# Gelu, the product with the shares and the token copy on two units at a time, in a new order of the work

## The chip, the cores and the metric

The kernel runs on all 8 cores of one Trainium2 chip, each on its own part of the data, with nothing exchanged between them. The time is the device time of the slowest core, in microseconds. Each core has the tensor engine (PE), the vector engine (DVE), the scalar engine (ACT), GpSimd (POOL) and the queue of SyncE (SP), which here issues all transfers. Each engine takes its own instructions strictly in order; semaphores order them between engines.

## The reference, cut to what matters

The input is 32 images of 64 channels and 56x56 pixels. A first block normalises over the channels, pools the image to five grids (16, 11, 8, 6 and 4 cells a side), adds a depthwise 3x3 convolution and a layer norm to each, lets the 256 cells of the 16x16 grid attend to the 237 others with 8 heads, and adds the result, resized to 56x56, to the image. A second block takes every pixel as a token:

```
t = t + moe(layernorm(t))         # 64 channels per token
  logits = tokens @ router.T                       # 8 experts
  the two largest probabilities, scaled to sum 1   # shares
  out = tokens + sum_e share_e * (gelu(tokens @ w1[e] + b1[e]) @ w2[e] + b2[e])
```

All eight experts are computed for every token; a share of zero drops the six that are not chosen.

## The kernel before, in words

A core has four images, as two pairs (the two images of a pair lie on the two halves of the 128 partitions). An image has 7 **chunks** of 448 pixels, so a core has 14 chunks. The first stage (normalising, pooling, convolutions, attention) fills somewhat less than the first half of the span. After it comes the expert stage, which walks over the 14 chunks.

For a chunk the expert stage does, with the names of the steps as they stand in the order lists:

- PE `resize` and DVE `attention` add the attention's result to the pixels; PE `centre2` takes the mean away and computes the router's logits, in two PSUM banks;
- ACT `square2`, DVE `ssq2` (sums of squares, and a copy of the logits out of PSUM), POOL `scale`, DVE `scale_tokens`, ACT `high` and POOL `low` make the normalised tokens in a high and a low part; PE `back` turns them round and ACT `tokens` copies them to SBUF, one instruction per image of the pair;
- DVE `top` (parts 0 to 5) picks the two largest logits, POOL `gap`, ACT `tanh` and `pair` and POOL `expert_shares` make the shares, PE `rows` turns them round, ACT `shares` copies them out, and SP writes them to DRAM (`store`) and reads them back four times, each copy spread over 64 partitions (`spread`), as the weights of the four expert pairs;
- the experts themselves: a **unit** is one of 4 expert pairs for one of the 2 images, so a chunk has 8 units. PE `first` (L1244) does the first layer of a unit in one PSUM bank, two matmuls w1h and w1l; ACT `gelu` (L1329) works in place in that bank; DVE `weigh` (L1418) multiplies it with the spread shares into SBUF; PE `second` (L1272) adds the second layer of the two units of an expert pair into the sum bank P_Y, which PE `open` starts with the tokens and the biases; DVE `y` (L1430) adds the sum to the pixels and SP `out` stores them.

The first layers go round four banks (P_Z = 1, 2, 6, 7): unit u waits until unit u-4 has been weighed. `second` waits for its units' `weigh`, `weigh` for its `gelu` and, with the first unit of a pair, for the `spread` of that pair. A spread waits until the same slot was weighed two chunks earlier.

The order of each engine's work is written out by hand: a list per engine (ORDER_PE, ORDER_ACT, ORDER_DVE, ORDER_POOL, ORDER_SP at L136 to L249) covers the first stage and the first chunks, and a short list (BODY_... at L251 to L271) is then repeated once a chunk, with the chunk's number counted up (`repeated`, L1495). In the body before, PE has two runs of second layers in a chunk, each of two expert pairs.

## Time and profile before

| | us |
|---|---|
| two runs | 276.76 and 274.0, median 275.38 |
| profiled execution | 279.14 |
| its span on the slowest core (3) | 277.3; the other cores 266.9 to 275.3 |
| PE busy on core 3 | 239.4 (86%) |
| PE weight load busy | 168.7 (61%) |
| DVE busy | 192.6 (69%) |
| ACT busy | 169.3 (61%) |
| POOL busy | 113.7 (41%) |

Busy time is the time in which an instruction of the engine was under way. Matmuls overlap each other, so the start-to-start distance of two of them is what one costs when they follow without a wait. The profile was taken on core 3, in an execution that took 279.14 us, 3.76 us more than the median of the two timed runs.

### The profile page before, as it was taken

Reading aid. Unit: us, or ns where it says so; the run is one execution under the profiler, and the core shown is the slowest. Engines: PE = TensorE matmul, PEld = TensorE weight load, DVE = VectorE, ACT = ScalarE, POOL = GpSimd, SP = SyncE. Lnnn points to the kernel's source line nnn. Section 1 sums busy time; section 2 is a strip of 40 time slices with the busy share of each in tenths; the row PEclk is TensorE's granted clock in tenths of the full one; section 3 lists DMA queues with packets and bytes.
Section 4 is the critical chain, followed back from the end, with each engine's and each line's share of the span. In section 5 each row is a group of like instructions: output and inputs, shape, how many; then the busy total and the mean of one; then the engine's idle time right before and its main releaser. Section 6 shows DMA issues by size and latency. Waiting matters only on the chain.

```text
span 277.3 us, 4765 instructions; the slowest of 8 cores (266.9 to 277.3 us)
## 1 busy us (share of the span) xinstructions
PE 239.4 (86%) x1380; PEld 168.7 (61%) x1380; DVE 192.6 (69%) x478; ACT 169.3 (61%) x388; POOL 113.7 (41%) x228
## 2 busy tenths in 40 slices
PE   4669377687997888879989999699999999999995
PEld 4659275565654766446647666557756757756551
DVE  0624494669836766467788968669889889889664
ACT  1513785372577235488766676467767777767852
POOL 6003269028401102546474554445545545545300
PEclk9968957985589655699999999799999999999999
DMA  6999300000000000026677174756755674674682
GB/s 147 250 326 334 98 0 1 2 0 1 0 2 0 2 0 1 1 45 226 175 183 266 43 263 73 232 170 212 258 179 195 232 222 148 240 240 157 226 272 84
DMA packets 16065, 38.16 MB, mean 138 GB/s; under 512 B 3028, under 2 KB 7988, under 8 KB 15800
## 3 DMA queue, kind: packets, MB, share of 16 engines
q1 hardware_dynamic: 16040, 37.86, 44.1%
q8 instruction: 12, 0.20, 0.3%
q14 instruction: 13, 0.11, 0.1%
HBM read 34.20 MB, written 3.65 MB: 136 GB/s over the span
## 4 chain that ended last, share of the span: by engine, by line
PE 34%; POOL 17%; issue 15%; DVE 13%; DMA 11%; ACT 7%; SPq 2%; DVEq 0%; POOLq 0%; ACTq 0%
POOL rstd L1443 5%; DMA early<-rows 5%; PE ps L601 4%; DMA poolm<-in_k_pool 4%; PE ps L1255 4%; POOL uts L1450 4%; DVE negmax L1088 3%; PE ps L703 3%; DVE early L977 3%; PE ps L1277 3%; PE ps L530 3%; PE ps L1202 2%; PE ps L576 2%; PE ps L537 2%; PE ps L767 2%
## 5 line engine op out<-in xcount | busy, mean ns | idle before, releaser
L1333 ACT ACTIVATE ps<-ps,b 128x448 f32<-128x448 f32 x112 | 63.1, 602 | 6.6 <-PE ps L1255 6.5
L1255 PE MATMUL ps<-us,w1h 128*128 128x448 f32 x112 | 45.2, 403 | 4.7 <-DVE prob L1426 3.8
L1277 PE MATMUL ps<-prob,w 128*64 128x448 f32 x224 | 48.8, 552 | 0.0
L1255 PE MATMUL ps<-us,w1l 128*128 128x448 f32 x112 | 41.3, 369 | 0.0
L1426 DVE TENSOR_TENSOR prob<-ps,prob 128x448 f32<-128x448 f32 x56 | 33.0, 616 | 5.8 <-ACT ps L1333 4.1
L1426 DVE TENSOR_TENSOR prob<-ps,early 128x448 f32<-128x448 f32 x56 | 33.0, 615 | 5.8 <-DMA early<-rows 4.1
L1255 PEld LDWEIGHTS ps<-us,w1h 128*128 128x128 f32 x112 | 21.3, 190 | 21.1 <-issue 19.6
L576 PE MATMUL ps<-center,xp 128*112 128x128 f32 x112 | 20.8, 357 | 13.8 <-DVE xn L1040 10.3
L576 PEld LDWEIGHTS ps<-center,xp 128*112 128x112 f32 x112 | 18.8, 245 | 14.8 <-issue 11.1
L1450 POOL TENSOR_TENSOR uts<-sq,uts 112x512 fp32r<-112x512 f32 x14 | 18.3, 1309 | 21.7 <-ACT uts L1306 21.7
L1277 PEld LDWEIGHTS ps<-prob,w 128*64 128x64 f32 x224 | 14.6, 136 | 18.8 <-issue 15.1
L892 ACT ACTIVATE prob<-ps 119x512 f32<-119x512 f32 (+1 forms) x32 | 17.5, 595 | 13.0 <-PE ps L537 12.9
L1088 DVE TENSOR_REDUCE negmax<-ps 128x2 f32<-128x474 f32 x32 | 19.5, 643 | 6.2 <-PE ps L530 6.1
L1443 POOL TENSOR_TENSOR rstd<-varr,misc 112x8 f32<-112x8 f32 x14 | 23.1, 1650 | 1.1
L1326 ACT ACTIVATE us<-ps 128x448 fp32r<-128x448 f32 x28 | 13.8, 541 | 15.1 <-PE ps L1240 15.1
L1255 PEld LDWEIGHTS ps<-us,w1l 128*128 128x128 f32 x112 | 21.4, 191 | 1.1
L1161 POOL TENSOR_TENSOR early<-early,planes 128x256 f32<-128x256 f32 x16 | 12.6, 790 | 21.4 <-ACT planes L1019 20.4
L530 PE MATMUL ps<-qk 32*128 32x238 f32 x64 | 16.6, 418 | 5.1 <-DVE negmax L1088 4.0
L1202 PEld LDWEIGHTS ps<-center,xp 128*112 128x112 f32 x112 | 15.1, 185 | 8.1 <-DVE xp L1352 5.3
L1032 DVE TENSOR_REDUCE ssq<-sq 112x8 f32<-112x512 f32 x14 | 9.4, 680 | 14.4 <-ACT sq L792 14.4
L1202 PE MATMUL ps<-center,xp 128*112 128x144 f32 x112 | 18.1, 307 | 0.7 <-DVE xp L1352 0.7
L601 PEld LDWEIGHTS ps<-poolm,xn 112*128 112x128 f32 x112 | 15.8, 220 | 4.3 <-DMA poolm<-in_k_pool 2.8
(134 smaller groups left out, 446.6 us busy)
## 6 DMA issues: line engine op xcount, KB each, us to landing
early<-rows SPq DMA_DIRECT2D x28, 448.0 KB, 5.5
prob<-rows SPq DMA_DIRECT2D x28, 448.0 KB, 5.9
xp<-in_x SPq DMA_DIRECT2D x14, 224.0 KB, 9.0
out_x<-xp SPq DMA_DIRECT2D x14, 224.0 KB, 2.1
prob<-in_k_resize SPq DMA_DIRECT2D x1, 1792.0 KB, 11.9
poolm<-in_k_pool SPq DMA_DIRECT2D x1, 1015.0 KB, 12.0
den<-parts_rows SPq DMA_DIRECT2D x4, 128.0 KB, 5.6
rows<-exact SPq DMA_DIRECT2D x28, 14.0 KB
```

The lines of the kernel that those rows point to most:

```text
L530: return nc.tensor.matmul(bank(score_bank(p, b, n), 128, NKE, 256 * g), qk[r, p, b, g, 128 * qt:128 * qt + 128], qk[r, p, b, g, NQ:NTE], s ...
L576: i = pe.matmul(bank(P_TOK[n % DEEP], TILE, 128, 128 * j), xp[:, p, at:at + TILE], center[:, 0:128], start=True, stop=True)
L601: i = pe.matmul(place.rearrange("p (a r) -> p a r", a=2)[:, :, 0:length], xn[:, (CHUNKS * p + k) % DEEP, 128 * j:128 * j + 128], poolm[:, ...
L892: act.activation(prob[0:n, b, u, a, :, :].rearrange("p g q -> p (g q)"), bank(exp_bank(p, b, m), n, 2 * NQ), ACT.Exp, scale=SCALE).then_in ...
L1088: dve.tensor_reduce(negmax[:, b, qt, row:row + 2], src, AX_X, ALU.max, negate=True).then_inc(max_ready, 1)
L1202: i = pe.matmul(bank((P_FA, P_FB)[j // 2], TILE, 144, 144 * (j % 2)), xp[:, p, at:at + TILE], center[:, :], start=True, stop=True)
L1255: i = pe.matmul(bank(P_Z[u % 4], 128, CHUNK), w[:, 128 * e:128 * e + 128], us[:, c % RING, b, :], start=(w is w1h), stop=(w is w1l))
L1277: pe.matmul(ps[C * b:C * b + C, P_Y, 0:CHUNK], w2[:, e, :], hidc[:, u % HIDC, :], start=False, stop=(e == EPAIRS - 1), skip_group_check=Tr ...
L1333: act.activation(z, z, ACT.Gelu, bias=b1[:, u // 2:u // 2 + 1]).then_inc(hid_ready, 1)
L1426: dve.tensor_tensor(hidc[:, u % HIDC, :], bank(P_Z[u % 4], 128, CHUNK), weights[c % 2][:, u, :], ALU.mult).then_inc(hidc_ready, 1)
L1443: pool.tensor_tensor(rstd2[:, :], varr[:, :], misc[0:TILE, M_NEGHALF:M_NEGHALF + G], ALU.pow).then_inc(rstd2_ready, 1)
L1450: pool.tensor_tensor(uts[:, :, :, C:2 * C].rearrange("p j b c -> p (j b) c"), ut[:, :, :, :].rearrange("p j b c -> p (j b) c"), uts[:, :, ...
```

## The change

1. `gelu` works on both units of an expert pair in one instruction, 128 partitions x 2 banks x 448, over the banks 1 and 2 or 6 and 7. It waits for both units' first layers.
2. `weigh` does the same on DVE. PE's first layer of either unit of pair e waits until pair e-2 has been weighed; `second` has one wait for the pair instead of one per unit. `spread` counts pairs.
3. `tokens` copies both images in one instruction, after both are turned round.
4. The copy of the logits goes from DVE (`ssq2`) to an ACT step of its own, `logit`.
5. All ten order lists are new. The entry lists cover up to a chunk more than before on ACT.

The core of it:

```diff
+        def hidden(e):
+            first = P_Z[2 * (e % 2)]
+            return ps[:, first:first + 2, 0:CHUNK]
-        def gelu(c, u):
+        def gelu(c, e):
             act = nc.scalar
-            after(act, z_ready, UNITS * c + u + 1)
-            z = bank(P_Z[u % 4], 128, CHUNK)
-            act.activation(z, z, ACT.Gelu, bias=b1[:, u // 2:u // 2 + 1]).then_inc(hid_ready, 1)
+            after(act, z_ready, UNITS * c + 2 * e + 2)
+            z = hidden(e)
+            act.activation(z, z, ACT.Gelu, bias=b1[:, e:e + 1]).then_inc(hid_ready, 1)
...
-        def weigh(c, u):
+        def weigh(c, e):
...
-            after(dve, w2_done, UNITS * c + u - HIDC + 1)
-            dve.tensor_tensor(hidc[:, u % HIDC, :], bank(P_Z[u % 4], 128, CHUNK), weights[c % 2][:, u, :],
+            after(dve, w2_done, UNITS * c + 2 * e + 2 - HIDC)
+            at = 2 * e % HIDC
+            dve.tensor_tensor(hidc[:, at:at + 2, :], hidden(e), weights[c % 2][:, 2 * e:2 * e + 2, :],
                               ALU.mult).then_inc(hidc_ready, 1)
...
         def first_layer(c, u):
-            after(pe, hidc_ready, UNITS * c + u - 3)
+            after(pe, hidc_ready, EPAIRS * c + u // 2 - 1)
         def second_layer(c, e):
+            after(pe, hidc_ready, EPAIRS * c + e + 1)
             for b in range(2):
                 u = 2 * e + b
-                after(pe, hidc_ready, UNITS * c + u + 1)
...
-        def tokens_out(c, b):
+        def tokens_out(c):
-            after(act, utr_ready, 2 * c + b + 1)
-            act.activation(us[:, c % RING, b, :], bank((P_FA, P_FB)[b], 128, CHUNK), ACT.Copy).then_inc(us_ready, 1)
+            after(act, utr_ready, 2 * c + 2)
+            act.activation(us[:, c % RING, :, :], ps[:, P_FA:P_FA + 2, 0:CHUNK], ACT.Copy).then_inc(us_ready, 2)
...
+        def logits_out(c):
+            act = nc.scalar
+            after(act, cen_ready, c + 1)
+            after(act, top_steps, ROUTE_STEPS * (c - 1) + 6)
+            act.activation(logit[:, :, :].rearrange("p (a j b) e -> p a j (b e)", a=2, j=2),
+                           centred()[:, :, :, 128:144], ACT.Copy).then_inc(logit_ready, 1)
```

The repeated lists of PE, ACT and DVE:

```diff
 BODY_PE = [
-    ("second", 1, 3), ("centre2", 4), ("first", 2, 2), ("first", 2, 3), ("first", 2, 4), ("rows", 3), ("open", 2),
-    ("first", 2, 5), ("first", 2, 6), ("resize", 5), ("first", 2, 7), ("second", 2, 0), ("second", 2, 1),
-    ("first", 3, 0), ("first", 3, 1), ("back", 4), ("second", 2, 2),
+    ("first", 2, 3), ("open", 2), ("rows", 3), ("first", 2, 4), ("first", 2, 5), ("second", 2, 0), ("first", 2, 6),
+    ("first", 2, 7), ("second", 2, 1), ("resize", 5), ("first", 3, 0), ("first", 3, 1), ("back", 4), ("second", 2, 2),
+    ("second", 2, 3), ("centre2", 5), ("first", 3, 2),
 ]
 BODY_ACT = [
-    ("square2", 3), ("gelu", 1, 2), ("gelu", 1, 3), ("shares", 2), ("gelu", 1, 4), ("gelu", 1, 5), ("high", 3),
-    ("gelu", 1, 6), ("gelu", 1, 7), ("tokens", 3, 0), ("tokens", 3, 1), ("tanh", 3), ("pair", 3), ("gelu", 2, 0),
-    ("gelu", 2, 1),
+    ("square2", 4), ("logit", 4), ("gelu", 2, 1), ("shares", 3), ("gelu", 2, 2), ("high", 4), ("gelu", 2, 3),
+    ("gelu", 3, 0), ("tanh", 4), ("pair", 4), ("tokens", 4),
 ]
 BODY_DVE = [
-    ("split_attention", 5), ("y", 1), ("weigh", 2, 0), ("weigh", 2, 1), ("ssq2", 4), ("weigh", 2, 2), ("top", 4, 0),
-    ("weigh", 2, 3), ("top", 4, 1), ("scale_tokens", 4, 0), ("scale_tokens", 4, 1), ("weigh", 2, 4), ("top", 4, 2),
-    ("weigh", 2, 5), ("weigh", 2, 6), ("top", 4, 3), ("top", 4, 4), ("top", 4, 5), ("weigh", 2, 7), ("attention", 5),
+    ("weigh", 1, 1), ("scale_tokens", 3, 0), ("scale_tokens", 3, 1), ("top", 3, 2), ("weigh", 1, 2), ("top", 3, 3),
+    ("top", 3, 4), ("top", 3, 5), ("weigh", 1, 3), ("attention", 4), ("split_attention", 5), ("y", 1),
+    ("weigh", 2, 0), ("ssq2", 4), ("top", 4, 0), ("top", 4, 1),
 ]
```

In the entry lists, the places of which the prediction speaks. PE, at the start, then where the first grid is normalised, and at the first expert chunk:

```diff
-    ("normalize", 0, 0), ("normalize", 0, 1), ("center", 0, 6), ("normalize", 0, 2), ("normalize", 0, 3),
+    ("normalize", 0, 0), ("center", 0, 6), ("normalize", 0, 1), ("normalize", 0, 2), ("normalize", 0, 3),
...
-    ... ("normalize", 1, 0), ("center", 1, 6), ("gcen", 0), ("normalize", 1, 1), ("gvar", 0), ...
+    ... ("normalize", 1, 3), ("center", 1, 5), ("gcen", 0), ("gvar", 0), ("normalize", 1, 4), ("center", 1, 6), ...
...
-    ("pv", 1, 1, 1), ("first", 0, 0), ("back", 1), ("first", 0, 1), ("first", 0, 2), ("first", 0, 3), ("centre2", 2),
-    ("first", 0, 4), ("second", 0, 0), ("rows", 1), ("first", 0, 5), ("first", 0, 6), ("second", 0, 1), ("resize", 3),
-    ("first", 0, 7), ("second", 0, 2), ("first", 1, 0), ("back", 2), ("first", 1, 1), ("first", 1, 2), ("centre2", 3),
-    ("first", 1, 3), ("second", 0, 3), ...
+    ("resize", 2), ("first", 0, 0), ("first", 0, 1), ("back", 1), ("first", 0, 2), ("first", 0, 3), ("centre2", 2),
+    ("rows", 1), ("open", 0), ("first", 0, 4), ("first", 0, 5), ("resize", 3), ("first", 0, 6), ("first", 0, 7),
+    ("second", 0, 0), ("second", 0, 1), ("first", 1, 0), ("first", 1, 1), ("first", 1, 2), ("back", 2),
+    ("second", 0, 2), ("second", 0, 3), ...
```

ACT at the first expert chunk, POOL around the attention of the second pair (`onorm`), and the repeated list of SP:

```diff
-    ("gelu_table", 0, 0), ("high", 1), ("osum", 1, 1), ("gelu", 0, 0), ("tokens", 1, 0), ("tanh", 1),
+    ("shares", 0), ("high", 1), ("osum", 1, 1), ("gelu_table", 0, 0), ("tanh", 1), ("pair", 1), ("tokens", 1),
+    ("gelu", 0, 0), ...
...
-    ... ("expert_shares", 2), ("scale", 3), ("onorm", 1, 0), ("onorm", 1, 1), ("low", 3), ...
+    ... ("expert_shares", 2), ("onorm", 1, 0), ("onorm", 1, 1), [then the body: ("scale", 3), ("low", 3), ...]
...
 BODY_SP = [
-    ("spread", 4, 2), ("spread", 4, 3), ("store", 5), ("out", 3), ("spread", 5, 0), ("spread", 5, 1),
+    ("spread", 3, 2), ("out", 1), ("spread", 3, 3), ("store", 4), ("spread", 4, 0), ("spread", 4, 1),
 ]
```

## Rows read from the trace of the kernel before

**Rows 1.** The page, part 4: the chain that ended last, share of the span by engine

```profile
PE 34%; POOL 17%; issue 15%; DVE 13%; DMA 11%; ACT 7%; SPq 2%; DVEq 0%; POOLq 0%; ACTq 0%
```

**Rows 2.** Windows: busy us (x instructions), granted clock, DMA share; two stretches of the stage

```profile
core 3: us, PE busy (x) PEld busy (x) DVE busy (x) ACT busy (x) POOL busy (x), PEclk, DMA share, GB/s
...
160.00:180.00 20.00, 17.65 (x89) 11.89 (x86) 14.57 (x42) 12.60 (x30) 9.79 (x23) 0.92 0.68 190
...
180.00:200.00 20.00, 20.00 (x113) 13.55 (x113) 16.54 (x45) 14.39 (x32) 9.86 (x24) 0.99 0.68 221
```

**Rows 3.** Timeline of PE, one chunk: start, us, engine, line, operation, tiles, count

```profile
197.65 0.46 PE L1255 MATMUL ps<-us,w1h 128*128 128x448 f32 x1
...
201.32 0.37 PE L1255 MATMUL ps<-us,w1h 128*128 128x448 f32 x1
201.53 0.36 PE L1255 MATMUL ps<-us,w1l 128*128 128x448 f32 x1
201.82 1.72 PE L1277 MATMUL ps<-prob,w 128*64 128x448 f32 x8
...
203.78 0.37 PE L1255 MATMUL ps<-us,w1l 128*128 128x448 f32 x1
...
206.91 1.23 PE L1202 MATMUL ps<-center,xp 128*112 128x144 f32 x8
207.89 0.46 PE L1255 MATMUL ps<-us,w1h 128*128 128x448 f32 x1
...
209.41 0.55 PE L1213 MATMUL ps<-eye,share 112*128 112x112 f32 x4
...
210.43 0.37 PE L1255 MATMUL ps<-us,w1h 128*128 128x448 f32 x1
```

**Rows 4.** Timeline of PE, a second-layer piece that stands alone

```profile
132.99 0.36 PE L1255 MATMUL ps<-us,w1l 128*128 128x448 f32 x1
133.28 0.97 PE L1277 MATMUL ps<-prob,w 128*64 128x448 f32 x4
...
134.49 0.37 PE L1255 MATMUL ps<-us,w1l 128*128 128x448 f32 x1
```

**Rows 5.** The page, part 5: groups by line, count | busy us, mean ns | idle before

```profile
L1333 ACT ACTIVATE ps<-ps,b 128x448 f32<-128x448 f32 x112 | 63.1, 602 | 6.6 <-PE ps L1255 6.5
...
L1426 DVE TENSOR_TENSOR prob<-ps,early 128x448 f32<-128x448 f32 x56 | 33.0, 615 | 5.8 <-DMA early<-rows 4.1
...
L1088 DVE TENSOR_REDUCE negmax<-ps 128x2 f32<-128x474 f32 x32 | 19.5, 643 | 6.2 <-PE ps L530 6.1
...
L1032 DVE TENSOR_REDUCE ssq<-sq 112x8 f32<-112x512 f32 x14 | 9.4, 680 | 14.4 <-ACT sq L792 14.4
```

**Rows 6.** Timeline of DVE, same chunk as Rows 3

```profile
204.46 0.23 DVE L1374 TENSOR_TENSOR pick<-pick,misc 112x64 f32<-112x64 f32 x1
...
207.06 0.62 DVE L1434 TENSOR_TENSOR xp<-ps,xp 128x448 f32<-128x448 f32 x1 [0.79 <-PE ps L1277]
208.16 1.15 DVE L1426 TENSOR_TENSOR prob<-ps,prob 128x448 f32<-128x448 f32 x2 [0.48 <-DMA prob<-rows]
209.23 0.67 DVE L1394 TENSOR_REDUCE ssq<-sq 112x8 f32<-112x512 f32 x1
209.82 0.21 DVE L1396 COPY logit<-ps 112x64 f32<-112x64 f32 x1
```

**Rows 7.** Timelines of POOL and of PE in the first stage

```profile
41.63 2.78 POOL L1161 TENSOR_TENSOR early<-early,planes 128x256 f32<-128x256 f32 x3 [0.58 <-ACT planes L1019]
...
45.69 1.76 PE L616 MATMUL ps<-early,center 128*128 128x493 f32 x2
```

**Rows 8.** Timeline of PE: its longest wait in the expert stage

```profile
176.55 0.45 PE L1255 MATMUL ps<-us,w1h 128*128 128x448 f32 x1 [2.35 <-DVE prob L1426]
```

**Rows 9.** Timeline of PE: the last second layer

```profile
270.87 3.23 PE L1277 MATMUL ps<-prob,w 128*64 128x448 f32 x16
```

More of the change, by code:

```diff
@@ L160 @@
-    ("first", 0, 7), ("second", 0, 2), ("first", 1, 0), ("back", 2), ("first", 1, 1), ("first", 1, 2), ("centre2", 3),
-    ("first", 1, 3), ("second", 0, 3), ("first", 1, 4), ("first", 1, 5), ("rows", 2), ("first", 1, 6), ("open", 1),
-    ("second", 1, 0), ("second", 1, 1), ("first", 1, 7), ("first", 2, 0), ("oproj", 1), ("back", 3), ("resize", 4),
-    ("first", 2, 1), ("first", 2, 2), ("first", 2, 3), ("centre2", 4), ("second", 1, 2), ("second", 1, 3),
-    ("first", 2, 4), ("rows", 3), ("open", 2), ("first", 2, 5), ("first", 2, 6), ("resize", 5), ("second", 2, 0),
@@ L165 @@
-    ("second", 2, 1), ("first", 2, 7), ("first", 3, 0), ("first", 3, 1), ("back", 4), ("second", 2, 2),
-    ("second", 2, 3), ("centre2", 5), ("first", 3, 2), ("first", 3, 3), ("first", 3, 4), ("first", 3, 5), ("rows", 4),
-    ("open", 3), ("second", 3, 0), ("second", 3, 1), ("first", 3, 6), ("first", 3, 7), ("resize", 6), ("first", 4, 0),
-    ("first", 4, 1), ("back", 5), ("second", 3, 2),
+    ("score", 1, 0, 4), ("sel", 1, 1), ("score", 1, 0, 5), ("score", 1, 0, 6), ("score", 1, 0, 7), ("score", 1, 1, 0),
@@ new lines @@
+    ("rows", 2), ("open", 1), ("first", 1, 6), ("first", 1, 7), ("second", 1, 0), ("second", 1, 1), ("second", 1, 2),
+    ("first", 2, 0), ("first", 2, 1), ("oproj", 1), ("back", 3), ("resize", 4), ("first", 2, 2), ("first", 2, 3),
+    ("centre2", 4), ("second", 1, 3), ("first", 2, 4), ("first", 2, 5), ("rows", 3), ("first", 2, 6), ("first", 2, 7),
+    ("open", 2), ("second", 2, 0), ("second", 2, 1), ("second", 2, 2), ("first", 3, 0), ("first", 3, 1), ("back", 4),
+    ("resize", 5), ("second", 2, 3), ("centre2", 5), ("first", 3, 2), ("first", 3, 3), ("open", 3), ("first", 3, 4),
@@ L169 @@
+    ("rows", 4), ("first", 3, 5), ("second", 3, 0), ("second", 3, 1), ("resize", 6), ("first", 3, 6), ("first", 3, 7),
+    ("first", 4, 0), ("first", 4, 1), ("back", 5), ("second", 3, 2), ("second", 3, 3), ("centre2", 6),
+    ("first", 4, 2),
 ]
 ORDER_ACT = [
-    ("sq", 0, 0), ("stat", 0, 0), ("sq", 0, 1), ("sq", 0, 2), ("stat", 0, 1), ("stat", 0, 2), ("sq", 0, 3),
-    ("sq", 0, 4), ("sq", 0, 5), ("stat", 0, 3), ("sq", 0, 6), ("stat", 0, 4), ("stat", 0, 5), ("sq", 1, 0),
-    ("stat", 0, 6), ("evac", 0), ("small_plane", 0, 0), ("plane", 0, 0), ("stat", 1, 0), ("small_plane", 0, 1),
@@ new lines @@
+    ("prob", 1, 1, 4), ("square2", 1), ("prob", 1, 1, 5), ("logit", 1), ("prob", 1, 1, 6), ("prob", 1, 1, 7),
+    ("shares", 0), ("high", 1), ("osum", 1, 1), ("gelu_table", 0, 0), ("tanh", 1), ("pair", 1), ("tokens", 1),
+    ("gelu", 0, 0), ("gelu", 0, 1), ("square2", 2), ("shares", 1), ("logit", 2), ("gelu", 0, 2), ("gelu", 0, 3),
+    ("high", 2), ("gelu", 1, 0), ("tokens", 2), ("tanh", 2), ("pair", 2), ("gelu", 1, 1), ("logit", 3),
+    ("square2", 3), ("gelu", 1, 2), ("shares", 2), ("gelu", 1, 3), ("high", 3), ("gelu", 2, 0), ("tokens", 3),
@@ L197 @@
+    ("tanh", 3), ("pair", 3), ("gelu", 2, 1), ("logit", 4), ("square2", 4), ("gelu", 2, 2), ("shares", 3),
+    ("gelu", 2, 3), ("high", 4), ("gelu", 3, 0), ("tokens", 4), ("tanh", 4), ("pair", 4), ("square2", 5),
+    ("logit", 5), ("gelu", 3, 1), ("shares", 4), ("gelu", 3, 2), ("high", 5), ("gelu", 3, 3), ("tanh", 5),
+    ("tokens", 5), ("pair", 5), ("gelu", 4, 0),
 ]
 ORDER_DVE = [
-    ("ssq", 0, 0), ("ssq", 0, 1), ("xn", 0, 0), ("xn", 0, 1), ("ssq", 0, 2), ("xn", 0, 2), ("ssq", 0, 3),
-    ("ssq", 0, 4), ("xn", 0, 3), ("ssq", 0, 5), ("xn", 0, 4), ("xn", 0, 5), ("ssq", 0, 6), ("xn", 0, 6),
@@ L240 @@
[L240 removed]
+    ("expert_shares", 1), ("scale", 2), ("low", 2), ("gap", 2), ("expert_shares", 2), ("onorm", 1, 0),
+    ("onorm", 1, 1),
 ]
 ORDER_SP = [
[L243 to L244 removed]
+    ("store", 0), ("spread", 0, 0), ("sums_out", 1), ("spread", 0, 1), ("spread", 0, 2), ("sums_in", 1),
@@ L908, in stage1_act @@
                 elif s[0] == "tokens":
[L909 removed]
+                    tokens_out(s[1])
                 elif s[0] == "tanh":
```

163 lines of the change are left out of this document (76 added, 87 removed).

## The prediction, made before the change was run

> **What bounds the kernel now.** I read the chain of waits first [rows 1]: PE carries 34% of it, POOL 17% and DVE 13%, so no engine owns the span, and the stages have to be read one by one. The windows [rows 2] split the expert stage. From 180 to 200 us PE is busy for all 20.00 us at a granted clock of 0.99, while DVE has 16.54 and ACT 14.39; from 160 to 180 us PE has only 17.65, at 0.92. Busy time of overlapping matmuls proves little, so I take the start-to-start distances from the timeline of one chunk [rows 3]. The chunk runs from 197.65 to 207.89, both the first unit behind `centre2`: 10.24 us. Inside it matmuls of 448 columns start 0.21 us apart (201.32, 201.53), and nearly every instruction starts where the one in front lets it. There is no wait in that chunk that a faster ACT or DVE could remove. **In its steady part the expert stage is as long as PE's own list of work**, and the change takes no matmul off that list.
>
> What is left to win is elsewhere: the first stage, which is bound by latency, and waits such as the one of 2.35 us at 176.55, where a first layer stood behind a `weigh` [rows 8].
>
> **The change part by part.**
>
> *Two units in one Gelu.* One unit costs 602 ns on average [rows 5]. No row shows 896 columns; the pair costs between 0.60 us, if the second half were free, and 1.20, twice the row. I take about 1.0, nearer to twice, since the columns have to be streamed either way. ACT has 5.6 us of idle time in 20 [rows 2], and PE's list covers both ends; if that cover were gone, ACT would save at most 4 x 0.2 = 0.8 us a chunk. Copying the tokens in one instruction is the same at a smaller scale, and costs nothing for the same reason.
>
> *Two units in one `weigh`.* One costs 615 ns, two back to back 1.15 us [rows 5, 6]. For the slope I use two reductions on DVE, 643 ns at 474 elements and 680 at 512 [rows 5]: 37 / 38 = 0.97 ns an element, so 448 more cost 0.44 and the pair 1.05. The ends are 0.62 and 1.23. Four pairs save 4 x 0.10 = 0.4 us of DVE a chunk. The logits' copy takes another 0.21 off DVE [rows 6] and puts about as much on ACT. Together 0.6 us of DVE a chunk, all beside PE's work, so I count it as nothing. Its cover is PE's 10.24; without it, it would be worth 14 x 0.6 = 8.5 us (rival B).
>
> *The price of the pair is latency.* Two units' first layers, one Gelu and one `weigh` must now all be through before two banks come free, where it was one of each. PE's list has room for that if DVE's order holds. Let T be the end of the last second layer of a chunk, where `centre2` starts (206.91). DVE takes `y` from T + 0.15 (207.06), then a pair's `weigh`, `ssq2`, four steps of `top` and the next `weigh`: 0.15 + 0.62 + 1.05 + 0.67 + 4 x 0.23 + 1.05 = 4.5 us [rows 6]. In the new list PE has until then `centre2` 0.98 (206.91 to 207.89), two units about 0.9, `rows` and `open` 1.02 (209.41 to 210.43), two units 0.9 and one second layer 0.9, so 4.7 us, before the unit that needs this `weigh`. **The margin is 0.2 us.** I count no loss here, and price it as rival C. What waits behind a late `weigh` is the whole of PE's list.
>
> *The order of the second layers.* This is the one edit that touches PE's list. Between two first layers a run of two expert pairs takes 201.53 to 203.78 = 2.25 us [rows 3]; a run of one takes 132.99 to 134.49 = 1.50 [rows 4]. Two runs of one cost 3.00, less the two first-layer distances of 0.21 that are counted twice, 2.58: 0.34 more than one run of two. The body before has two runs a chunk; the new one has three, since pairs 0 and 1 are parted by two first layers. One of the parted runs is followed by `resize`, which has a start of its own to pay before too, so I take 0.30; the ends are 0 (PE has slack I don't see) and 0.34. The body covers chunks 4 to 13, so ten runs more; in chunk 0 the entry list has two fewer (four lone pieces become two runs). Net 8 x 0.30 = **+2.4 us**, on the path.
>
> *The first stage.* In the old list `gcen` of the first pair stands behind `center` of (1, 6) and starts at 45.69; POOL's last sum for it is done at 41.63 + 2.78 = 44.41 [rows 7]. In the new list it stands ahead of that step, so up to 1.3 us are to be had, and the pooling of the second pair, which moved ahead, is out of the way of the first scores. Against it, `center` (0, 6) now stands in front of the second pooling step, where it waits for a normalised tile that `normalize` (0, 1) used to cover: about 0.7 us. The rest of the lists is reshuffled by a place or two. Ends -4 and +2; I take **-1.0**.
>
> *The entry.* ACT's first Gelu moves behind the table load, `tanh`, `pair` and `tokens`; the resize of chunk 2 and `open` move out of the way of the first unit; POOL's `scale` of chunk 3 moves behind `onorm`. These are a microsecond each, in both directions: 0, ends -1.5 and +2.
>
> *Transfers.* `store` and `spread` keep their distance to the `weigh` that uses them; no queue is moved past another but `out`, one place, which waits for a `y` that is long done. A late spread still stops PE: `weigh` stood 0.48 us for one at 208.16 [rows 6], and PE's 2.35 [rows 8] ended with a `weigh` too. 0, ends -2 and +2.
>
> *The end.* The last chunk's four second layers run in one block of 3.23 us from 270.87 [rows 9]. In the new list two of them stand between the last units, so up to 1.6 us are hidden; the last pair's Gelu and `weigh` are each 0.4 longer than a unit's. I take **-0.4**, ends -1.2 and +0.6.
>
> The sum is 2.4 - 1.0 - 0.4 = +1.0 us, against the profiled execution's 279.14: 280.1. That execution stands 3.76 us above the median of the two runs, 275.38, and its wait of 2.35 us is part of that. For the median the sum gives **276.4 us**. About 2% (5.5 us: below 269.9 or above 280.9) is what a measurement of this kernel can tell from no change.
>
> **The rivals.**
>
> A, the forecast: PE's list bounds, plus a little; 276.4, with its own range of 272.5 to 280. Chance 0.50.
>
> B: PE is not what bounds the chunk, and the freed time on DVE and ACT shortens it. For it: DVE at 16.54 of 20 is close behind, POOL is in the chain with 17% [rows 1], and the weight loads fill only 13.55 of 20 us [rows 2]. Against it: the 0.21 us between starts, without a gap. It would give 276.4 - 2.4 (no price for runs) - 8.5 = 265.5 at the most and about 268 if three quarters of it come. Chance 0.10. The Trainium skill, Perfetto Trace Analysis, Identifying the Most-Contended Engine, speaks for this rival: it holds matmul busy time to be a bad measure of how near PE is to its limit and wants the share of weight loads instead, which in that window is 68%. By that rule PE would have a third of its time to spare and the sum would be B's; by the row of starts it has none, and I follow the row.
>
> C, slower: `weigh` of the second expert pair is late in each chunk, and PE stands before the third pair's next unit. It decides as soon as DVE's 4.5 us exceed PE's 4.7 less a handover, that is if the pair's `weigh` costs 1.15 or more instead of 1.05, or if the spread for the first pair lands later than `y`. If the pair costs twice a single, 1.23, the path grows by 2 x 0.18 to 4.9, and with a handover of 0.1 each chunk loses 0.3; with a Gelu of 1.2 behind `square2` and `logit` 0.5. Over 12 chunks that is 6 us: 282.4. Against it: nothing in the old rows is that tight, and a lost 0.3 lets the rest of DVE's list catch up. Chance 0.20.
>
> D: the new first stage pays more than I found, both image pairs gaining what `gcen` shows, -4 instead of -1: about 272.5, and below 269.9 only where a spread's wait goes as well. For it: the stage is latency-bound, and any order that starts one chain earlier carries through. Against it: DVE's and PE's work in it is the same. Chance 0.20.
>
> **How the numbers follow.** The predicted time is A's, 276.4. Over 2% faster: B's 0.10 and a quarter of D's, 0.05, so 0.15. Over 2% slower: three quarters of C's, 0.15, and 0.03 of A's upper end, so 0.18. Within: 0.67. The range runs from 270 to 283: it leaves out B (0.10), a little of D, and C where it costs more than 6 us (0.07).
>
> **What would show it.** In the new profile the steady chunk, from the unit behind `centre2` to the next, should last 10.5 us, with lone second layers of 0.9 in it and no wait on PE; DVE's share of a 20 us window should fall from 16.5 to about 15.5. `gelu` should read near 1.0 us and `weigh` near 1.05. `gcen` should start about 1 us earlier. If the chunk is below 10.2, B holds and the starts misled me; if PE shows waits on `weigh` in each chunk, C does. What would make the prediction wrong altogether is a first stage moved by more than 4 us either way, since no row shows the new order.

## The result: slower by 2.9%

| | before | changed |
|---|---|---|
| median, us | 277.16 (10 runs, 274.0 to 280.18) | 285.63 (11 runs, 282.15 to 287.13) |
| ratio | 1 | 1.029, 95% interval 1.0221 to 1.036 |
| profiled execution, us | 279.14 | 284.66 |
| spans of the cores in it, us | 266.9 to 277.3 | 271.8 to 282.5 |

Medians are of all runs; a ratio compares undisturbed runs alone, on the same chip. 2.9% of 277 is 8.0 us; the two profiled executions differ by 5.5. The forecast was 276.4, no change.

The page of the changed kernel, busy time by engine and the groups that the change touches (line, engine, operation, tiles, count, then busy us, mean ns, idle before and its releaser):

```profile
PE 250.4 (89%) x1380; PEld 173.2 (61%) x1380; DVE 192.8 (68%) x408; ACT 163.5 (58%) x332; POOL 112.1 (40%) x228
...
L1337 ACT ACTIVATE ps<-ps,b 128x896 f32<-128x896 f32 x56 | 54.7, 978 | 29.9 <-PE ps L1254 28.9
...
L1436 DVE TENSOR_TENSOR prob<-ps,prob 128x896 f32<-128x896 f32 x28 | 30.4, 1085 | 7.2 <-ACT ps L1337 4.2
L1436 DVE TENSOR_TENSOR prob<-ps,early 128x896 f32<-128x896 f32 x28 | 30.3, 1084 | 7.2 <-ACT ps L1337 6.0
```

A pair's Gelu takes 978 ns where two units took 2 x 602, a pair's product 1085 ns where two took 2 x 615 [rows 5]. So the merged instructions are indeed cheaper. PE still has its 1380 matmuls, but is busy 250.4 us instead of 239.4. (The page of the changed kernel is of core 4, with a mean granted clock of 0.866, that of before of core 3, with 0.889.)

**A steady chunk.** PE's timeline in the changed kernel, core 4 (start, us, engine, line, operation, tiles, count):

```profile
200.08 0.46 PE L1254 MATMUL ps<-us,w1h 128*128 128x448 f32 x1
...
202.91 0.97 PE L1276 MATMUL ps<-prob,w 128*64 128x448 f32 x4
203.81 0.47 PE L1254 MATMUL ps<-us,w1h 128*128 128x448 f32 x1
...
204.82 0.97 PE L1276 MATMUL ps<-prob,w 128*64 128x448 f32 x4
205.72 0.67 PE L1227 MATMUL ps<-resize,osplit 128*128 128x448 f32 x2
...
207.90 1.72 PE L1276 MATMUL ps<-prob,w 128*64 128x448 f32 x8
209.63 1.21 PE L1201 MATMUL ps<-center,xp 128*112 128x144 f32 x8
210.58 0.46 PE L1254 MATMUL ps<-us,w1h 128*128 128x448 f32 x1
```

From the first unit behind `centre2` to the next it is 210.58 - 200.08 = 10.50 us, where [rows 3] had 10.24. The three runs of second layers stand at 202.91, 204.82 and 207.90; no line has a wait. The same distances repeat on every core.

**The first stage.** PE, DVE and POOL of the changed kernel on core 0, three timelines of the same stretch:

```profile
38.58 1.06 PE L571 MATMUL ps<-center,xp 128*112 128x128 f32 x8
43.37 1.98 PE L611 MATMUL ps<-early,center 128*128 128x493 f32 x2 [3.73 <-DVE early L974]
```

```profile
37.74 1.05 DVE L1065 TENSOR_REDUCE early<-small_planes 128x52 f32<-128x468 f32 x1 [0.18 <-ACT small_planes L1016]
38.69 4.58 DVE L974 SCALAR_TENSOR_TENSOR early<-early,convw 128x121 f32<-128x121 f32 x4
43.19 0.67 DVE L1029 TENSOR_REDUCE ssq<-sq 112x8 f32<-112x512 f32 x1
```

```profile
37.75 2.27 POOL L1160 TENSOR_TENSOR early<-early,planes 128x256 f32<-128x256 f32 x3
39.97 3.22 POOL L1173 CAST resize<-prob 128x3584 fp32r<-128x3584 f32 x1
```

PE waits 3.73 us before `gcen`, the first group centring, and what it waits for is four convolution taps on DVE that last 4.58 us. (A tap is one of the nine places of the 3x3 convolution; a step `conv` does one tap in two instructions, for the grids of 121 and 64 cells, and these are the last two steps.) They end at 43.27, just behind POOL's conversion of the resize table (`resize_made`), 39.97 + 3.22 = 43.19. Taken singly, the first three of the four take 0.63, 0.27 and 0.71 us, and the last nearly all the rest:

```profile
40.08 3.18 DVE L974 SCALAR_TENSOR_TENSOR early<-early,convw 128x64 f32<-128x64 f32 x1
```

The same form took 0.27 us at 39.25. On each of the eight cores this last instruction starts 0.11 to 0.12 us behind the conversion, lasts 3.18 or 3.19 and ends 0.08 behind it. Before, on core 0, the last two instructions took 0.52 us at 38.77, POOL's conversion began at 41.41 behind two short ones, and `gcen` at 40.97, without a wait:

```profile
38.77 0.52 DVE L977 SCALAR_TENSOR_TENSOR early<-early,convw 128x121 f32<-128x121 f32 x2
```

```profile
40.97 0.99 PE L616 MATMUL ps<-early,center 128*128 128x493 f32 x2
```

**Where the time lies.** Starts of the units on PE, mean of the eight cores of the two profiled executions: the first unit of the expert stage at 122.3 before and 122.4 after, its first three chunks 33.5 and 36.1 us, the next ten 103.0 and 103.7, the last chunk from its first unit to the end of the span 13.1 and 14.6. That is 4.9 us longer for the mean core. The first stage is level only in this mean. On the three cores of before whose granted clock stays at 0.87 or more from 38 to 46 and from 46 to 58 us (0, 2, 4) the first unit starts at 118.5 to 119.2; the other five fall to 0.75 or less in one of the two stretches and start it at 122.7 to 126.0. In the changed kernel no core stays up: each has 0.78 or less between 46 and 58 us, and the first units start at 119.5 to 126.0. The ten chunks lose only 0.7 although a steady one is 0.26 longer, because before had stray waits in them, as that of [rows 8].

### The profile page after: what moved, and what is told of

Its sections match the earlier page's. It is cut to its first block, busy times and chain, and to the rows that moved or that the text cites. A ratio compares the mean times of both kernels' runs of the same rounds, so it can differ in the third digit from the quotient of the medians.

```text
span 282.5 us, 4614 instructions; the slowest of 8 cores (271.8 to 282.5 us)
## 1 busy us (share of the span) xinstructions
PE 250.4 (89%) x1380; PEld 173.2 (61%) x1380; DVE 192.8 (68%) x408; ACT 163.5 (58%) x332; POOL 112.1 (40%) x228
## 3 DMA queue, kind: packets, MB, share of 16 engines
q1 hardware_dynamic: 16040, 37.86, 44.4%
## 4 chain that ended last, share of the span: by engine, by line
PE 40%; POOL 17%; issue 15%; DVE 13%; DMA 7%; ACT 6%; SPq 1%; POOLq 0%; DVEq 0%; ACTq 0%
PE ps L596 7%; PE ps L1254 6%; PE ps L1276 6%; POOL rstd L1453 5%; DMA poolm<-in_k_pool 4%; POOL uts L1460 4%; DVE negmax L1085 4%; PE ps L571 4%; PE ps L525 2%; DMA sums<-sums_rows 2%; PE ps L698 2%; PE ps L1201 2%; DVE prob L1436 2%; POOL share L1498 2%; POOL pick L1480 2%
## 5 line engine op out<-in xcount | busy, mean ns | idle before, releaser
L1337 ACT ACTIVATE ps<-ps,b 128x896 f32<-128x896 f32 x56 | 54.7, 978 | 29.9 <-PE ps L1254 28.9
L1276 PE MATMUL ps<-prob,w 128*64 128x448 f32 x224 | 52.2, 573 | 0.5 <-DVE prob L1436 0.5
L1436 DVE TENSOR_TENSOR prob<-ps,prob 128x896 f32<-128x896 f32 x28 | 30.4, 1085 | 7.2 <-ACT ps L1337 4.2
L1436 DVE TENSOR_TENSOR prob<-ps,early 128x896 f32<-128x896 f32 x28 | 30.3, 1084 | 7.2 <-ACT ps L1337 6.0
L571 PE MATMUL ps<-center,xp 128*112 128x128 f32 x112 | 22.7, 370 | 11.1 <-DVE xn L1037 6.0
L1276 PEld LDWEIGHTS ps<-prob,w 128*64 128x64 f32 x224 | 13.0, 139 | 20.3 <-issue 11.9
L887 ACT ACTIVATE prob<-ps 119x512 f32<-119x512 f32 (+1 forms) x32 | 17.8, 595 | 13.1 <-PE ps L532 12.8
L596 PEld LDWEIGHTS ps<-poolm,xn 112*128 112x128 f32 x112 | 20.7, 283 | 1.6 <-issue 1.0
L596 PE MATMUL ps<-poolm,xn 112*128 112x88 f32 (+3 forms) x112 | 21.1, 367 | 0.3 <-DMA poolm<-in_k_pool 0.3
L1160 POOL TENSOR_TENSOR early<-early,planes 128x256 f32<-128x256 f32 x16 | 11.1, 696 | 24.2 <-ACT planes L1016 23.0
L525 PEld LDWEIGHTS ps<-qk 32*128 32x128 f32 x64 | 11.7, 264 | 10.6 <-issue 8.8
```

The lines of the kernel that those rows point to most:

```text
L525: return nc.tensor.matmul(bank(score_bank(p, b, n), 128, NKE, 256 * g), qk[r, p, b, g, 128 * qt:128 * qt + 128], qk[r, p, b, g, NQ:NTE], s ...
L571: i = pe.matmul(bank(P_TOK[n % DEEP], TILE, 128, 128 * j), xp[:, p, at:at + TILE], center[:, 0:128], start=True, stop=True)
L596: i = pe.matmul(place.rearrange("p (a r) -> p a r", a=2)[:, :, 0:length], xn[:, (CHUNKS * p + k) % DEEP, 128 * j:128 * j + 128], poolm[:, ...
L887: act.activation(prob[0:n, b, u, a, :, :].rearrange("p g q -> p (g q)"), bank(exp_bank(p, b, m), n, 2 * NQ), ACT.Exp, scale=SCALE).then_in ...
L1276: pe.matmul(ps[C * b:C * b + C, P_Y, 0:CHUNK], w2[:, e, :], hidc[:, u % HIDC, :], start=False, stop=(e == EPAIRS - 1), skip_group_check=Tr ...
L1337: act.activation(z, z, ACT.Gelu, bias=b1[:, e:e + 1]).then_inc(hid_ready, 1)
```

## The experiments

All times are against the kernel before, on the same chip. The steady chunk is from the first unit of a chunk to that of the next on PE, the entry is chunks 0 to 2 in the mean of the cores, both worked out from the starts in the traces.

| kernel | median us | ratio, 95% interval | steady chunk us | entry us |
|---|---|---|---|---|
| before | 276.6 to 277.6 | 1 | 10.24 | 33.5 |
| changed | 285.63 | 1.029 (1.0221 to 1.036) | 10.49 | 36.1 |
| e1, two runs | 287.39 | 1.040 (1.0326 to 1.0475) | 11.15 | 34.3 |
| e2, SP's entry | 283.85 | 1.0226 (1.0148 to 1.0304) | 10.49 | 36.4 |
| e3, old first stage | 281.27 | 1.0142 (1.0069 to 1.0215) | 10.49 | 35.0 |
| e4, pairs in the old order | 287.25 | 1.0344 (1.0256 to 1.0432) | 10.86 | 36.8 |
| e5, taps first | 282.14 | 1.013 (1.0073 to 1.0187) | 10.49 | 33.7 |
| e6, SP's and POOL's entry | 283.16 | 1.0183 (1.0134 to 1.0231) | 10.49 | 36.2 |
| e7, Gelu pairs, old order | 283.97 | 1.0188 (1.0124 to 1.0253) | 10.58 | 36.0 |
| e8, product pairs, old order | 288.28 | no interval | 10.89 | 35.4 |
| e9, short conversions first | 281.64 | 1.017 (1.0126 to 1.0215) | 10.49 | 34.0 |
| e10, new first stage, old expert stage | 277.74 | 1.0051 (1.0016 to 1.0087) | 10.23 | 34.6 |
| e12, new order, single units | 281.86 | 1.0148 (1.009 to 1.0207) | 10.44 | 35.7 |
| e13, e9 and e12 | 279.74 | 1.0074 (1.003 to 1.0117) | 10.44 | 35.5 |

My first theory had three parts: the third run of second layers costs 0.25 us a chunk, transfers that SP's new list puts in front of two spreads cost the entry 2 us or more, and the first stage is level. The rivals were the pairing itself, ACT's new order, and the first stage.

**e1, the third run taken away.** In the repeated part of PE's list:

```
-    ("first", 2, 5), ("second", 2, 0), ("first", 2, 6), ("first", 2, 7), ("second", 2, 1),
+    ("first", 2, 5), ("first", 2, 6), ("first", 2, 7), ("second", 2, 0), ("second", 2, 1),
```

> The changed kernel with one step moved in the repeated part of PE's list: the second layers of expert pair 0 stand next to those of pair 1 again, so a chunk has two runs of second layers instead of three. If the third run is what a chunk pays (10.49 us in the changed kernel against 10.24 before), the steady chunk falls to about 10.24 and ten chunks give back 10 x 0.25 = 2.5 us, so some 283 instead of 285.6. If the chunk is longer because Gelu and the product come in pairs, it stays at 10.49, or waits of PE take the place of the saved starts, and the time stays at 285.6.

It is not 2.5 us faster than the changed kernel; its median is nearly 2 us above, with intervals that overlap, and the chunk grows to 11.15 us, which leaves no doubt. PE and DVE of it, core 4:

```profile
189.44 0.36 PE L1254 MATMUL ps<-us,w1l 128*128 128x448 f32 x1
190.57 0.44 PE L1254 MATMUL ps<-us,w1h 128*128 128x448 f32 x1 [0.77 <-DVE prob L1436]
```

```profile
187.83 0.69 DVE L1398 TENSOR_REDUCE ssq<-sq 112x8 f32<-112x512 f32 x1 [0.18 <-ACT sq L1288]
...
189.34 1.08 DVE L1436 TENSOR_TENSOR prob<-ps,prob 128x896 f32<-128x896 f32 x1
```

The seventh unit now stands 0.77 us for the second pair's product, which ends at 190.42. In the changed kernel the lone second layer (0.90 us, 202.91 to 203.81) lies in exactly this place, and DVE's line for that product shows how closely it fits:

```profile
202.52 1.08 DVE L1436 TENSOR_TENSOR prob<-ps,early 128x896 f32<-128x896 f32 x1
```

It ends at 203.60, 0.21 before PE's 203.81; in e1 PE starts 0.15 behind the end of the product (190.42 to 190.57), so some 0.06 is to spare. The third run is not a defect of the order but what hides the wait for the pair; without it the wait costs more than the run.

**e4, the pairing alone.** The kernel before with the paired instructions, each at the place of the pair's second unit, and the old order otherwise:

```
-    ("weigh", 2, 0), ("weigh", 2, 1), ("ssq2", 4), ("weigh", 2, 2), ("top", 4, 0), ("weigh", 2, 3),
+    ("weigh", 2, 0), ("ssq2", 4), ("top", 4, 0), ("weigh", 2, 1),
```

> The kernel before with nothing but the pairing: Gelu, product and tokens take two banks in one instruction, each where the second unit of the pair stood in the old lists; the logits' copy stays on DVE. If the pairing is free by itself, as I predicted, the time is that of before, 277.2, within 1 us, and a steady chunk keeps 10.24 us. If a pair's longer way through Gelu and product holds up PE, waits appear in each chunk before a first layer, some 0.3 to 0.5 us in each of 14 chunks, and the time is 281 to 284. If the freed 0.4 us of DVE in a chunk were worth something, it would be 271 to 275.

The second case: 287.25 and a chunk of 10.86. A PE line of each chunk, and the product that ends at 191.13 before it:

```profile
191.28 0.44 PE L1249 MATMUL ps<-us,w1h 128*128 128x448 f32 x1 [0.31 <-DVE prob L1425]
```

```profile
190.05 1.08 DVE L1425 TENSOR_TENSOR prob<-ps,prob 128x896 f32<-128x896 f32 x1
```

**e7 and e8, the two pairings apart**, in the old order. In e7 only Gelu is paired and counts both units, so that the product goes on unit by unit; in e8 only the product:

```
+            after(act, z_ready, UNITS * c + 2 * e + 2)
+            act.activation(hidden(e), hidden(e), ACT.Gelu, bias=b1[:, e:e + 1]).then_inc(hid_ready, 2)
...
+            after(dve, hid_ready, UNITS * c + 2 * e + 2)
+            dve.tensor_tensor(hidc[:, at:at + 2, :], hidden(e), weights[c % 2][:, 2 * e:2 * e + 2, :],
+                              ALU.mult).then_inc(hidc_ready, 2)
```

> The kernel before with only Gelu in pairs; the product, the tokens and everything else take one unit at a time, in the old order. All pairings together made a steady chunk 10.86 us instead of 10.24. If it is Gelu's pair that comes too late for the product behind it, the chunk is 10.5 to 10.9 us and the time 281 to 287. If the later Gelu is hidden and only the product's pair holds up PE, the chunk stays at 10.24 and the time at 277, within 1 us.

> The kernel before with only the product in pairs; Gelu, the tokens and everything else take one unit at a time, in the old order. If the product's pair is what holds up PE (the first of two banks comes free only with the second), the chunk is 10.5 to 10.9 us and the time 281 to 287, and this kernel and the one with Gelu's pairs alone share the 0.62 us of both between them. If the product's pair is hidden, the chunk stays at 10.24 and the time at 277, within 1 us.

Gelu's pair alone makes the chunk 10.58 us, the product's alone 10.89, as much as both (10.86). They do not share the 0.62: the product's pair alone brings all of it, and Gelu's pair, which alone costs 0.35, adds nothing. In e8 PE waits once in each chunk, for the pair's product and with it for its bank, core 0:

```profile
193.69 0.44 PE L1252 MATMUL ps<-us,w1h 128*128 128x448 f32 x1 [0.44 <-DVE prob L1428]
...
203.76 0.37 PE L1252 MATMUL ps<-us,w1l 128*128 128x448 f32 x1
204.56 0.44 PE L1252 MATMUL ps<-us,w1h 128*128 128x448 f32 x1 [0.44 <-DVE prob L1428]
```

That unit starts 0.80 us behind the instruction before it instead of 0.20, which is the 0.6 of the chunk. Other places for the pair in DVE's list were not tried here; the new order is one.

**e12, the new order without the pairs.** In the changed kernel each `gelu` and `weigh` becomes two, one behind the other:

```
-    ("weigh", 2, 0), ("ssq2", 4), ("top", 4, 0), ("top", 4, 1),
+    ("weigh", 2, 0), ("weigh", 2, 1), ("ssq2", 4), ("top", 4, 0), ("top", 4, 1),
```

> The changed kernel with single units: Gelu and product take one unit in one instruction again, the two of a pair one behind the other at the pair's place; tokens and logits stay as changed, and all five lists keep the new order. If the third run of second layers is what a steady chunk pays, it stays at 10.49 us, though nothing is paired any more, and the time stays near 285. If the third run costs nothing and the pairing is what is left of the 0.25 us, the chunk is 10.24 and the time 282 to 283. The last chunk, 6.97 us or more from its first unit to its last against 6.0 before, shows in the same way whether it pays for the pairs (falls to about 6.2) or for the order (stays at 7).

Both, in part. The chunk is 10.44 us, so 0.20 of the 0.25 stays without the pairs and belongs to the new order of PE's list, whose third run of second layers is the one thing in it that I had priced; 0.05 is the pairs'. The last chunk takes 13.9 us to the end instead of 14.6. The time falls by 3.8 us to 281.86. The traces place less than half of that: ten chunks x 0.05, 0.7 at the end and 0.4 in the entry, 1.6 us for the mean core, whose first unit starts 0.4 later than in the changed kernel. Where the rest goes was not found.

**e3, the old first stage under the new expert stage.** Everything up to the second pair's scores takes the order of before on PE, ACT, DVE and POOL; around `gcen` and the taps, for example:

```
-    ("normalize", 1, 3), ("center", 1, 5), ("gcen", 0), ("gvar", 0), ("normalize", 1, 4),
-    ("center", 1, 6), ("proj", 0), ("value", 0),
+    ("center", 1, 5), ("normalize", 1, 0), ("center", 1, 6), ("gcen", 0), ("normalize", 1, 1),
+    ("gvar", 0), ("normalize", 1, 2), ("proj", 0), ("value", 0),
...
-    ("small_sum", 0), ("conv", 0, 7), ("conv", 0, 8), ("ssq", 1, 5),
+    ("small_sum", 0), ("ssq", 1, 4), ("conv", 0, 8), ("xn", 1, 3), ("ssq", 1, 5),
```

> The changed kernel with the first stage (everything up to the scores of the second image pair) in the order of before on PE, ACT, DVE and POOL; the expert stage keeps the new order. If the new first stage gives back what I predicted, this kernel is 1 us slower than the changed one, about 286.6. If the first stage is where the loss lies, it falls to 281 or below. By the traces, in which the first unit starts at 122.4 us in the mean of the cores in both kernels, it stays at 285.6, within 1 us.

281.27 and `gcen` back at 41.3 us in the mean of the cores, from 44.9: the first stage holds a good part of the loss, and my reading that it was level fell. That sent me to the taps.

**e5, the two taps ahead of the small pools' sum**, in DVE's list of the changed kernel:

```
+    ("conv", 0, 7), ("conv", 0, 8),
     ("small_sum", 0),
-    ("conv", 0, 7), ("conv", 0, 8),
```

> The changed kernel with two steps of DVE moved: the last two taps of the first pair's middle pools stand ahead of the sum of the small pools again, as before. In the changed kernel four of these instructions take 4.58 us from 38.69 (core 0) and end with POOL's conversion of the resize table (39.97 to 43.19), and the group centring, which reads them, starts at 43.37 instead of 40.97. If DVE cannot run beside that conversion, moving the two taps ahead of it brings the centring back to about 41 us, the first unit from 122.4 to about 120.3 in the mean of the cores, and the time falls by some 2 us, to 283.5. If the taps were late for another reason, or the later order of PE holds the centring, it starts at 43 to 44 as now and the time stays at 285.6.

282.14. On core 4 the four instructions take 1.90 us from 37.52 and `gcen` starts at 41.15. But POOL's four sums, beside which all four now run, take 3.89 us there, and `gcen` waits 1.48, until they are done.

**e9, the same without touching DVE**, in POOL's list:

```
-    ("resize_made", 0), ("round", 0),
+    ("round", 0), ("resize_made", 0),
```

> The changed kernel with two steps of POOL exchanged: the two short conversions (1.0 us together) stand ahead of the long one of the resize table again, as before; DVE's list stays as changed. If DVE's four taps took 4.58 us because POOL's long conversion ran beside them, they now end before it begins and take about 1.9 us as in the kernel where they were moved; the group centring starts at 41 to 42 us instead of 43.4 to 44 on the undisturbed cores, and the time falls by some 2 us, to 283.5. If it is DVE's own order that made them late, nothing changes: 43.4 and 285.6.

The first case. DVE and POOL on core 0:

```profile
38.25 2.00 DVE L974 SCALAR_TENSOR_TENSOR early<-early,convw 128x121 f32<-128x121 f32 x4
```

```profile
36.52 3.04 POOL L1160 TENSOR_TENSOR early<-early,planes 128x256 f32<-128x256 f32 x4 [1.05 <-ACT planes L1016]
...
40.47 3.17 POOL L1173 CAST resize<-prob 128x3584 fp32r<-128x3584 f32 x1
```

4.58 us have become 2.00 with DVE's list unchanged; the time falls by 4.0 us to 281.64, the ratio from 1.029 to 1.017. So it is POOL's conversion beside the taps. `gcen` itself starts at 41.2 to 41.8 us on cores 0, 3 and 5, but at 44.4 in the mean of the cores (44.9 in the changed kernel): cores 2, 4, 6 and 7, at a granted clock of 0.50 to 0.57 from 20 to 28 us, start it at 45.7 to 48.0. The first scores behind it start at 54.4 in the mean, 56.9 in the changed kernel and 55.2 before. e3, e5 and e9 end alike (1.013 to 1.017), so none of the three shows a loss in the first stage beyond this one. The Trainium skill, SBUF — State Buffer, Who interferes with whom, says that a DVE instruction with two SBUF inputs contends with a GpSimd instruction that reads SBUF, since its second input comes through a read interface that the two share. A tap reads the grid and the sum so far, both in SBUF; this trace agrees, with 4.58 against 2.00 for the four and 3.18 against 0.27 for the last.

**e2 and e6, the entry.** e2 puts SP's first twelve steps back in the old order, which moves `sums_out` behind `spread` (0, 1) and `parts_in` behind `spread` (1, 1); e6 has POOL's `scale` of chunk 3 ahead of `onorm` besides:

```
-    ("spread", 1, 0), ("parts_in", 1), ("spread", 1, 1),
+    ("spread", 1, 0), ("spread", 1, 1), ("parts_in", 1),
```

```
+    ("scale", 3),
     ("onorm", 1, 0), ("onorm", 1, 1),
```

> The changed kernel with the first twelve steps of SP's list in the order of before: the spreads (0, 1) and (1, 1) stand ahead of the two steps of the second pair's softmax sums that had been put in front of them. If these two transfers are what makes PE wait in the first chunks (2.60 us before the unit (1, 6), whose product waits for its spread), that wait falls below 0.5 us, chunks 0 to 2 together shrink from 36.1 us (mean of the cores) to about 34, and the time falls by 2 to 4 us, to 282 to 283.5. If ACT's order is behind it (the first Gelu behind the table load, tanh, pair and tokens), the waits stay where they are and the time stays at 285.6.

> The kernel with the old order of SP's first twelve steps, and besides POOL's scale of chunk 3 ahead of the second pair's attention outputs again, as before. With SP's order alone the wait had moved from the second chunk into the third (15.1 us), where the tokens of chunk 3 stand behind POOL's 2.5 us for the outputs and that step waits for its own transfer. If that place on POOL is the cause, the third chunk falls to about 12.5 us, chunks 0 to 2 from 36.4 to about 34, and the time to some 281.5. If it is the transfer itself that is late, PE waits for the output projection instead, chunks 0 to 2 stay above 36 us and the time stays at 284.

In the changed kernel the cause looked plain. SP's queue on core 4 issues the four transfers of `parts_in` between two spreads, and PE stands 2.60 us for the product that needs the second (its Gelu had ended at 142.92, the product starts at 146.33):

```profile
136.57 0.52 SPq L1594 DMA_DIRECT2D prob<-rows  x1
137.18 1.94 SPq L1630 DMA_DIRECT2D den<-parts_rows  x4
139.22 1.82 SPq L1594 DMA_DIRECT2D prob<-rows  x3
```

```profile
147.57 0.44 PE L1254 MATMUL ps<-us,w1h 128*128 128x448 f32 x1 [2.60 <-DVE prob L1436]
...
148.56 4.17 PE L1276 MATMUL ps<-prob,w 128*64 128x448 f32 x12
```

e2 takes this wait away, but `parts_in` is then late: POOL's `onorm` waits for it and runs 2.50 us, the `scale` of chunk 3 stands behind it, and PE's `back` of chunk 3 waits there instead (core 1 of e2):

```profile
140.92 2.50 POOL L751 TENSOR_TENSOR onorm<-osum,den 128x512 f32<-128x512 f32 x2 [2.34 <-DMA den<-parts_rows]
```

```profile
148.16 1.64 PE L1239 MATMUL ps<-eye,uts 112*128 112x112 f32 x8 [1.47 <-POOL uts L1460]
```

The entry stays at 36.4, and at 36.2 in e6, where PE waits 0.75 us for `onorm` and then 0.95 for the tokens (core 4). Each of the two orders pays for one of the two transfers, and the ratios of both runs overlap that of the changed kernel. Nor is the 36.1 of the changed kernel fixed: e1, e5 and e9 keep its entry lists and have 34.3, 33.7 and 34.0. My theory of the spreads fell as the account of a lasting loss; 0.2 to 0.8 us of the 2.6 stay with the lists, and the rest comes and goes between executions for a reason that I did not settle. What PE's idle time in the entry ends with tells the two apart (mean of the cores): with ACT's `tokens` and `shares` 0.65 us in the changed kernel, 0.65 to 0.70 in e1, e5 and e9, none before; with a product 2.50, then 0.75 to 1.14, 0.55 before. By these waits the lasting part lies at ACT, whose new order was one of the rivals and was not moved by itself in any run.

**e10, a mixture that might beat both**: in the kernel before, the lists of PE, ACT, DVE and POOL take the new order up to the first unit, with e5's mend; behind it everything stays.

```
-    ("resize", 2), ("open", 0), ("pv", 1, 1, 0), ("pv", 1, 1, 1), ("first", 0, 0), ("back", 1),
+    ("pv", 1, 1, 0), ("pv", 1, 1, 1), ("resize", 2), ("open", 0), ("first", 0, 0), ("back", 1),
```

> A mixed kernel: the first stage in the new order with the two taps ahead of the small pools' sum, and behind it the expert stage as before, one unit at a time in the old order and with the old list on SP. If the new first stage is worth something once the two taps are out of the way (the first scores at 51.1 us where the kernel before has 52.1 at best, 1.0 us less from the output projection to the first unit), this is 275 to 276, 1 to 2 us under the kernel before. If the new first stage gives nothing, 277, and with a lower granted clock on more cores between 40 and 55 us, 278 to 279.

277.74, slower than before by 0.5% (0.16 to 0.87). The first scores start at 55.7 us in the mean of the cores, 55.2 before; e5, with the same first stage, had 54.5, so this mean moves by a microsecond between executions. No kernel here beats the one before.

**e13, e12 and e9 together**, the single units and

```
-    ("resize_made", 0), ("round", 0),
+    ("round", 0), ("resize_made", 0),
```

> The changed kernel with both: single units at the pairs' places, and POOL's two short conversions ahead of the long one. Alone they took 3.8 us (units) and 4.0 us (conversions) off the 285.6 of the changed kernel. If they are separate losses at different places, they add up: 277.8, what is then left over the kernel before being the third run of second layers (10.44 us a chunk instead of 10.24). If both had only taken away the same waits of the slowest core, the time stays at 280.5 or above.

279.74 and a ratio of 1.0074. By the ratios the two should leave 1.029 - 0.012 - 0.0142 = 1.0028, just under the interval (1.003 to 1.0117); within the noise they add up. What is left, 0.7% or 2.0 us, has the size of ten third runs of 0.20, but the trace, of an execution of 282.4 us, does not show it to be that: against before the ten chunks are 0.5 us longer in the mean of the cores, the entry 2.0 and the last chunk 0.8.

## Why the prediction was wrong, point by point

- **What bounds.** PE's list bounds the steady chunk, as read from the starts, and the chunk of 10.5 us with lone second layers of 0.9 and no wait came as forecast. The rival by the weight loads' share did not come: they fill 13.52 of 20.99 us in two chunks after (64%), and PE has not a gap in them.
- **The pairs' price.** 1.0 and 1.05 were forecast, 0.98 and 1.085 came. The saving beside PE did not: DVE was to have 0.6 us less in a chunk and has 9.12 us busy where before had 8.85 and 9.07. A product back to back already started 0.53 us behind the one ahead of it, so four pairs save less than 0.1 each; and one step of `top` grew from 0.22 to 0.57 us beside POOL's `low` (205.24 to 206.53):

```profile
206.05 0.57 DVE L1370 TENSOR_TENSOR pick<-pick,top 112x64 f32<-112x64 f32 x1
```

- **The pair's latency, 0. This step failed too.** The margin of 0.2 us for the second pair's product was right (0.21), and rival C's wait did not come in the steady chunk. But I costed the pairing at nothing and the third run as a mere price of the order. They are one thing: the pair costs 0.62 us a chunk in the old order (e4), and the new order buys that off with 0.20 to 0.25. At the end, where no such filler stands, the pair is waited for. Undoing the pairs alone takes 1.4% off (e12), some 3.9 us, of which the traces place less than half.
- **The order of the second layers, +2.4.** 0.30 a run was forecast; the chunk, which has one run more, grew by 0.20 with single units (e12) and by 0.25 with pairs. (2.58 less 2.25 is 0.33, not 0.34.) The ten chunks came out 0.7 longer in the profiled executions, not the 2.5 of ten times 0.25, because the one before had waits of its own; so the sum of this step did not come, and its reason was half right.
- **The first stage, -1.0. This step failed.** `gcen` was to start 1 us earlier and starts 2.4 us later on core 0. I took POOL's last sum for what it waits for and never placed DVE's last two taps, which had moved behind another step, against POOL's list, where the long conversion had moved forward. Undoing that is worth 1.2% (e9), some 3.3 us of the 8.0. The 1.3 us to be had were also read from one core alone: [rows 7] are of core 3, whose granted clock was 0.71 from 38 to 46 us; on core 0 of before the last sum ended at 40.57 and `gcen` started at 40.97.
- **The entry, 0.** It came out at +2.6 in the profiled execution, +0.2 to +0.8 in e1, e5 and e9. "No queue is moved past another but `out`" was false: two spreads had moved behind transfers. It did not turn out to be the cause of a lasting loss; what stayed, by PE's waits, is 0.65 us that end with ACT.
- **The end, -0.4.** It is +1.5 in the mean of the cores and +0.9 between the shortest. I let 1.6 us of second layers be hidden and priced the last pair's way at 0.8; but the last second layer waits for that pair, on core 4 by 0.55, and single units take 0.7 of the 1.5 back (e12):

```profile
276.15 1.72 PE L1276 MATMUL ps<-prob,w 128*64 128x448 f32 x8
278.42 0.97 PE L1276 MATMUL ps<-prob,w 128*64 128x448 f32 x4 [0.55 <-DVE prob L1436]
```

- **The level.** The median of two runs, 275.38, was 1.8 us under that of ten. The ratio forecast was 1.004 against 1.029.

The Trainium skill, Perfetto Trace Analysis, Optimizing Scalar/DVE Operations, has the rule that speaks against this change: where these engines are not saturated but make bubbles on another, smaller instructions may let work be done sooner. e4 and e12 agree with it, at 0.62 us a chunk in the old order and 3.8 us of the whole in the new one.

## What to carry to other kernels

Merging instructions on engines that had time to spare bought nothing here and lengthened every hand-over; before doing it, count what the engine behind must find to do meanwhile, and take that filler as the price. When an order moves, look for pairs of DVE and POOL instructions that come to lie side by side, above all a long POOL conversion beside DVE work with two inputs in SBUF. Read what is to be won on more than one core: here one at a low granted clock showed room that the others did not have. And a wait that ends with a late transfer is not cured by issuing it earlier if another transfer that PE needs has to go behind it.
